# Projection worked in chunks of 768 columns instead of whole batches

**Profile.** How to read it: one execution, slowest core, us unless ns; L and a number is a source line. 1 busy time by engine, 2 the same in 40 slices (tenths; PEclk the granted TensorE clock), 3 DMA queues, 4 the chain that set the end, 5 groups by cost and what they waited for, 6 DMA issues and landing times. The chain is left out here.

```text
span 20633.3 us, 235759 instructions
## 1 busy us (share of the span) xinstructions
PE 15358.4 (74%) x59692; PEld 5861.5 (28%) x59692; DVE 17645.7 (86%) x14540; ACT 11475.0 (56%) x16181; POOL 15968.9 (77%) x5612
## 2 busy tenths in 40 slices
PE   5567766667676777777667766677776699989999
PEld 3311111111111111111111111111111355556666
DVE  4399999999999999999999999999999322248988
ACT  6656666666666666666666666666666211125555
POOL 3399999999999999999999999999999433314444
PEclk8766666666666666666666666666666799999999
DMA  3377777777777777777777777777777233323333
GB/s 162 144 179 174 179 177 176 177 174 179 178 175 178 174 179 178 175 180 174 178 178 175 178 174 179 177 175 178 175 180 176 89 110 114 109 83 114 112 113 111
DMA packets 1422037, 3296.41 MB, mean 160 GB/s; under 512 B 293106, under 2 KB 516101, under 8 KB 1377285
## 3 DMA queue, kind: packets, MB, share of 16 engines
q1 hardware_dynamic: 1420548, 3279.76, 60.9%
HBM read 2555.89 MB, written 700.71 MB: 158 GB/s over the span
## 5 line engine op out<-in xcount | busy, mean ns | idle before, releaser
L662 POOL TENSOR_TENSOR dbu<-du,bb 128x1536 f32<-128x1536 f32 x3072 | 10534.1, 3442 | 1023.1 <-DVE h L766 1003.3
L766 DVE TENSOR_TENSOR_SCAN h<-psum_da,dbu 128x768 f32<-128x768 f32 (+1 forms) x6144 | 10475.7, 1740 | 193.4 <-ACT psum_da L572 167.5
L572 ACT ACTIVATE psum_da<-delta,a_neg 128x768 f32<-128x768 f32 x6144 | 5516.9, 903 | 5005.3 <-DVE h L766 4953.4
L773 DVE TENSOR_TENSOR h<-h,psum_c 128x1536 f32<-128x1536 f32 x2304 | 3976.4, 1726 | 1.0 <-PE psum_c L409 1.0
L426 PE MATMUL psum_y<-h,fold 128*32 128x384 f32 x24576 | 3650.7, 704 | 1.4 <-DVE h L773 1.1
L409 PE MATMUL psum_c<-parts,pick 96*128 96x384 bf16 x2304 | 997.1, 433 | 3284.3 <-DVE h L773 3283.4
L670 POOL TENSOR_TENSOR h<-h,cb 128x1536 f32<-128x1536 f32 x768 | 2438.3, 3175 | 0.0
L1235 PE MATMUL proj_psum<-proj_y,proj_w 128*128 128x384 f32 x6144 | 1991.3, 487 | 17.2 <-ACT proj_y L1312 17.2
L409 PEld LDWEIGHTS psum_c<-parts,pick 96*128 96x128 bf16 x2304 | 233.3, 101 | 5578.5 <-DVE h L773 5484.9
L1279 DVE SCALAR_TENSOR_TENSOR proj_xin<-proj_psum,proj_bias,proj_xin 128x768 f32<-128x768 f32 x192 | 195.4, 1018 | 1550.2 <-PE proj_psum L1235 1507.5
L417 PE MATMUL psum_y<-u,diag_d 128*128 128x384 f32 x1536 | 1113.2, 879 | 531.6 <-DVE z L781 531.6
(11 more groups left out here) (240 smaller groups left out, 20401.5 us busy)
## 6 DMA issues: line engine op xcount, KB each, us to landing
delta<-delta_spill SPq DMA_DIRECT2D x1536, 384.0 KB, 6.9
du<-delta_spill SPq DMA_DIRECT2D x1536, 384.0 KB, 12.5
bb<-bc_spill SPq DMA_DIRECT2D x6144, 96.0 KB, 2.5
delta_spill<-delta SPq DMA_DIRECT2D x384, 384.0 KB, 2.7
delta_spill<-du SPq DMA_DIRECT2D x384, 384.0 KB, 3.2
cb<-bc_spill SPq DMA_DIRECT2D x1536, 96.0 KB, 2.4
xs<-normed_input SPq DMA_DIRECT2D x640, 192.0 KB, 3.3
norm_x<-in_x SPq DMA_DIRECT2D x64, 1152.0 KB
```

The lines of the kernel that those rows point to most:

```text
L572: act.activation(psum_da[k % DA_RING][:, 1:LC + 1], delta4[k // DS % 2][:, b, :], ACT.Exp, scale=a_neg[:, g * DB + b:g * DB + b + 1]).then ...
L662: pool.tensor_tensor(dbu[k // 2 % DBU_RING][:, :, 1:LC + 1], du4[k // DS % 2][:, b:b + 2, :], spread(bb[g][:], 2, LC), ALU.mult).then_inc( ...
L766: dve.tensor_tensor_scan(hk[:, t:LC + 1], psum_da[k % DA_RING][:, t:LC + 1], dbu[k // 2 % DBU_RING][:, k % 2, t:LC + 1], 0.0, ALU.mult, AL ...
L773: dve.tensor_tensor(h[:, g * DB:(g + 1) * DB, t:t + HB], h[:, g * DB:(g + 1) * DB, t + 1:t + 1 + HB], spread(psum_c[:, 0:HB], DB, HB), ALU ...
```

**Old kernel.**

| | us |
|---|---|
| time before, median of 3 (20628.57 to 20643.65) | 20634.94 |
| the profiled execution's own time | 20635.09 |
| its span in the profile | 20633.3 |
| PE busy over the span | 15358.4 (74%) |
| DVE busy over the span | 17645.7 (86%) |
| POOL busy over the span | 15968.9 (77%) |
| ACT busy over the span | 11475.0 (56%) |
| products of the projection (L1235), PE busy | 1991.3 |

**Task.**

```python
def _ln(x, g, b, eps=1e-05):
    mu = x.mean(-1, keepdims=True)
    var = ((x - mu) ** 2).mean(-1, keepdims=True)
    return (x - mu) / jnp.sqrt(var + eps) * g + b
...
ym = ym.reshape(B, N_CHUNKS, L, dm).transpose(0, 2, 1, 3).reshape(B, L, C)
ym = _ln(ym, ln_gamma, ln_beta)
out = jnp.einsum('blc,oc->blo', ym, proj_w) + proj_b
return out.transpose(0, 2, 1).reshape(B, proj_w.shape[0], H, W)
...
x = x + _L0_conv_ref(_gn(x), L0_conv_ln_gamma, L0_conv_ln_beta, ...)
```

**Change tried.** The unit of the projection's loop is now one chunk of 768 positions of all 1024 channels (8 tiles of 128 x 768) instead of a batch. Three such chunks have a place in memory (`TRIO = 3`). The norm of chunk e + 1 runs beside the 8 units of chunk e, with the mean behind unit 1 of it and the variance behind unit 4; TensorE waits at the start of a chunk for the norm of that chunk. Ahead of the loop one chunk is normed instead of three. Chunk e + 2 is loaded when the products of chunk e - 1 are done, in 8 transfers of 384 KB in place of 8 of 1152 KB for a batch. The first chunk's load is issued ahead of the constants and the weights, the second's behind them. There are four residual slots instead of three. In the diff, some renamed indices are left out.

```diff
-NORM_AT = 5
-NORM_STEP = 6
+MEAN_AT, ADD_AT, MORE_AT, VAR_AT = 1, 2, 3, 4
+TRIO = 3
 
...
-        UNITS = NT * CH
-        SLOTS = 3
+        UNITS = 2 * CH
+        SLOTS = 4
         ADDS = NT - 1
...
-        y = [[sb(f"y{j}_{k}", [P, L]) for k in range(NT)] for j in range(2)]
+        y = [[sb(f"y{j}_{k}", [P, LC]) for k in range(NT)] for j in range(TRIO)]
...
         @block.sync
         def _(sp):
+            def load(i, e):
+                sp.wait_ge(s_mm, i * (UNITS * NT) + ((e - TRIO + 1) * NT + CREDIT))
+                for k in range(NT):
+                    sp.dma_start(y[e % TRIO][k][:], rows(src, i, e, k)).then_inc(s_y[e % TRIO], 16)
+
+            def residual(i, q):
+                e, m = divmod(q, NT)
+                sp.dma_start(xin[q % SLOTS][:], part(res, i, e, m)).then_inc(s_x[q % SLOTS], 16)
+
+            load(0, 0)
             for t, s in ((ones[:], d["ones"]), (bias[:], d["proj_b"]), (gamma[:], d["gamma"]), (beta[:], d["beta"])):
                 sp.dma_start(t, s).then_inc(s_w, 16)
-
-            def load(n, j):
-                sp.wait_ge(s_mm, n * UNITS + (CREDIT - UNITS))
-                for k in range(NT):
-                    sp.dma_start(y[j][k][:], src[bass.ds(n * NT + k, 1), :, :].rearrange("a p t -> (a p) t")).then_inc(s_y[j], 16)
-
-            def free(n, q):
-                return s_st[q % SLOTS], n * (UNITS // SLOTS * 16) + (q // SLOTS + 1) * 16
-
-            def residual(n, q):
-                m, c = divmod(q % UNITS, CH)
-                sp.dma_start(xin[q % SLOTS][:], res[bass.ds(n * NT + (q // UNITS * NT + m), 1), :, c * LC:(c + 1) * LC]
-                             .rearrange("a p t -> (a p) t")).then_inc(s_x[q % SLOTS], 16)
-
-            load(0, 0)
             for k in range(NT):
                 sp.dma_start(w[:, k, :], d["proj_t"][k * P:(k + 1) * P, :]).then_inc(s_w, 16)
+            load(0, 1)
             for q in range(2):
                 residual(0, q)
 
             def body(i, last):
-                for j in range(2):
-                    n = i * 2 + j
-                    if not (last and j == 1):
-                        load(n + 1, 1 - j)
-                    for q in range(UNITS):
-                        m, c = divmod(q, CH)
-                        ready = s_ev, n * UNITS + (q + 1 + CREDIT)
-                        if not (last and j == 1 and q + 2 >= UNITS):
-                            wait_for(sp, ready, free(n, q + 2))
-                            residual(n, q + 2)
+                for e in range(UNITS):
+                    if not (last and e + 2 >= UNITS):
+                        load(i, e + 2)
+                    for m in range(NT):
+                        q = e * NT + m
+                        ready = s_ev, i * (UNITS * NT) + (q + 1 + CREDIT)
+                        if not (last and q + 2 >= UNITS * NT):
+                            r = (q + 2) % SLOTS
+                            wait_for(sp, ready, (s_st[r], i * (UNITS * NT // SLOTS * 16) + ((q + 2) // SLOTS + 1) * 16))
+                            residual(i, q + 2)
                         else:
                             wait_for(sp, ready)
-                        sp.dma_start(dst[bass.ds(n * NT + m, 1), :, c * LC:(c + 1) * LC].rearrange("a p t -> (a p) t"),
-                                     xin[q % SLOTS][:]).then_inc(s_st[q % SLOTS], 16)
+                        sp.dma_start(part(dst, i, e, m), xin[q % SLOTS][:]).then_inc(s_st[q % SLOTS], 16)
 
...
+            mean(0, 0)
+            variance(0, 0)
...
-                for j in range(2):
-                    n = i * 2 + j
-                    pe.wait_ge(s_af, n * (CH * NT) + (CH * NT + CREDIT))
-                    for q in range(UNITS):
-                        m, c = divmod(q, CH)
-                        pe.wait_ge(s_ev, n * UNITS + (q - 1 + CREDIT))
+                for e in range(UNITS):
+                    pe.wait_ge(s_af, i * (UNITS * NT) + (e * NT + NT + CREDIT))
+                    for m in range(NT):
+                        q = e * NT + m
+                        pe.wait_ge(s_ev, i * (UNITS * NT) + (q - 1 + CREDIT))
                         for k in range(NT):
                             for a in range(2):
-                                t = c * LC + a * HB
-                                ins = pe.matmul(psum[q % 2][:, a, 0:HB], w[:, k, m * P:(m + 1) * P], y[j][k][:, t:t + HB],
+                                ins = pe.matmul(psum[q % 2][:, a, 0:HB], w[:, k, m * P:(m + 1) * P], y[e % TRIO][k][:, a * HB:(a + 1) * HB],
                                                 start=(k == 0), stop=(k == NT - 1))
                         ins.then_inc(s_mm, 1)
-                        if not (last and j == 1):
-                            if chunk(q, 0) is not None:
-                                mean(n + 1, chunk(q, 0))
-                            if chunk(q, 3) is not None:
-                                variance(n + 1, chunk(q, 3))
+                        if not (last and e + 1 == UNITS):
+                            if m == MEAN_AT:
+                                mean(i, e + 1)
+                            if m == VAR_AT:
+                                variance(i, e + 1)
 
...
-            for c in range(CH):
-                centre(0, 0, c)
-                add_squares(0, c, range(ADDS))
+            centre(0, 0)
+            add_squares(0, 0, range(ADDS))
 
             def body(i, last):
-                for j in range(2):
-                    n = i * 2 + j
-                    for q in range(UNITS):
-                        m, r = q // CH, q % SLOTS
-                        dve.wait_ge(s_mm, n * UNITS + (q + 1 + CREDIT))
-                        dve.wait_ge(s_x[r], n * (UNITS // SLOTS * 16) + (q // SLOTS + 1) * 16)
+                for e in range(UNITS):
+                    for m in range(NT):
+                        q = e * NT + m
+                        r = q % SLOTS
+                        dve.wait_ge(s_mm, i * (UNITS * NT) + (q + 1 + CREDIT))
+                        dve.wait_ge(s_x[r], i * (UNITS * NT // SLOTS * 16) + (q // SLOTS + 1) * 16)
                         xr = halves(xin[r][:])
                         dve.scalar_tensor_tensor(out=xr, in0=banks(psum[q % 2]), scalar=bias[:, m:m + 1], in1=xr,
                                                  op0=ALU.add, op1=ALU.add).then_inc(s_ev, 1)
-                        if not (last and j == 1):
-                            if chunk(q, 0) is not None:
-                                centre(n + 1, 1 - j, chunk(q, 0))
-                            if chunk(q, 1) is not None:
-                                add_squares(n + 1, chunk(q, 1), range(0, 4))
-                            if chunk(q, 2) is not None:
-                                add_squares(n + 1, chunk(q, 2), range(4, ADDS))
+                        if not (last and e + 1 == UNITS):
+                            if m == MEAN_AT:
+                                centre(i, e + 1)
+                            if m == ADD_AT:
+                                add_squares(i, e + 1, range(0, 4))
+                            if m == MORE_AT:
+                                add_squares(i, e + 1, range(4, ADDS))
 
...
-            for c in range(CH):
-                norm(0, 0, c)
+            norm(0, 0)
 
             def body(i, last):
-                for j in range(2):
-                    if not (last and j == 1):
-                        for c in range(CH):
-                            norm(i * 2 + j + 1, 1 - j, c)
+                for e in range(1, UNITS + 1):
+                    if not (last and e == UNITS):
+                        norm(i, e)
 
...
+                        pool.wait_ge(s_y[e % TRIO], i * (UNITS // TRIO * 16 * NT) + (e // TRIO + 1) * 16 * NT)
```

More of the change, by code:

```diff
@@ L1132, in project @@
         s_w, s_eps = sem("weights_loaded"), sem("eps_set")
-        s_y = [sem(f"y{j}_loaded") for j in range(2)]
+        s_y = [sem(f"y{j}_loaded") for j in range(TRIO)]
         s_x = [sem(f"x{r}_loaded") for r in range(SLOTS)]
@@ L1139, in project @@
         s_xn, s_af = sem("normed"), sem("scaled")
-        def cut(t, c):
-            return t[:, c * LC:(c + 1) * LC]
         def halves(t):
@@ L1148, in banks, with part, rows @@
             return t[:, :, 0:HB]
-        def chunk(q, after):
-            c, r = divmod(q - NORM_AT - after, NORM_STEP)
-            return c if r == 0 and 0 <= c < CH else None
+        def part(ap, i, e, k):
+            b, c = divmod(e, CH)
+            return ap[bass.ds(i * (2 * NT) + (b * NT + k), 1), :, c * LC:(c + 1) * LC].rearrange("a p t -> (a p) t")
+        def rows(ap, i, e, k):
+            b, c = divmod(e, CH)
+            flat = ap.rearrange("n p t -> (n p) t")
+            return flat[bass.ds(i * (2 * NT * P) + (b * NT + k) * P, P), c * LC:(c + 1) * LC]
         ctx.callback(clear_semaphores, nc, sems)
@@ L1181, in body @@
             def body(i, last):
-                for j in range(2):
-                    n = i * 2 + j
```

(119 more changed lines are left out.)

**Forecast.** TensorE was taken to bound the projection from first to last product, behind a nearly idle start. Two norms (100.5 us) plus the first load (15) less returning matmuls (5) gave 110 us saved: 20524 us, range 20508 to 20545.

**Effect.** About level: a run takes 0.49% less time than it did.

| | us |
|---|---|
| before, median of 5 on the same chip | 20634.94 (20628.57 to 20643.65) |
| after, median of 5 | 20536.47 (20527.70 to 20538.27) |
| ratio after to before, 95% interval | 0.9951 (0.9937 to 0.9966) |
| the profiled execution after, its span | 20536.47, 20534.7 |

The change takes about 98 us away. The forecast sum was 110 us, so the first question of the profile is where each part went. The span is cut at marks that both traces have: the first memset of VectorE in the projection (the stage's start), the first and the last product, and the first operation of the gated stage behind its constants (`gate_smax`).

What follows compares the result with a forecast made beforehand.

Steps and rivals of the forecast that it cites:

- The forecast sum: Projection stage: 100.5 us for two norms plus 15 for the first load, less 5 for added matmuls, gives 110 us saved.
- a shorter start: Ahead of the projection's first product, where TensorE does nearly nothing: two norms leave and the first load shrinks.
- 100.5 us for two norms: Ahead of the first product: two of the three norms of 50.3 us each leave the start, saving 100.5 us.
- 15 us for the first load: Projection's start: loading 3.1 MB takes about 7.5 us plus some 2 us latency instead of 24.7, some 15 us saved.
- the loop keeps its pace: Projection's loop: after the variance behind unit 4, 31 us are left for about 19 us of norm work.
- 5 us more for the mean and variance matmuls of two chunks: Projection's loop: two more chunks' mean and variance matmuls return, 8 records for each chunk, costing 5 us.
- The way to a slower kernel that it named: Projection's loop: norms missing their chunk cost 10 us at each of 23 boundaries, giving 20755 us; chance of slower 0.02.
- residuals wait less behind smaller loads: Projection's loop: loads come in smaller bursts, so residuals wait less; no size given.
- The stages stand behind barriers, so only the projection's stretch moves.: Whole kernel: barriers separate the stages, so only the projection's time changes; no change counted for other stages.

**Why the prediction was right, and which part it lacked.**

The prediction was 20524 us, 20508 to 20545; measured were 20536.47. The direction, the main mechanism (a shorter start) and the range held; one step failed. Point by point:

- It said that TensorE stands nearly idle ahead of the first product and that this start is what shortens, by 100.5 us for two norms and 15 us for the first load. The start went from 178.0 to 62.3 us, 115.7 us less, and this is the main cause of the outcome. With two norms put back ahead of the first product in the changed kernel, and every other part of the change kept, the first product came 103.3 us later. That kernel took 20688.31 us, 50 us more than the one before, because its gated stage was 59.0 us longer; without these its span of 20688.4 us would be 4 us under that of the kernel before (20633.3), so of the gain of 98 us nearly nothing was left. With the first load alone cut in the kernel before, the first product came 12.8 us earlier. The term of 15 us was right partly by luck: from the load's issue to the first tile sum it went from 24.7 to 11.0 us, 13.7 less and not 15, and another 1.7 us came from issuing the load ahead of the four constants, which the sum didn't have.
- It said that the loop keeps its pace, with 5 us more for the mean and variance matmuls of two chunks. The loop went from 2038.1 to 2042.1 us. TensorE waited for a norm once in 24 chunks, at the start (each later norm was ready 13.6 us early), and was busy for all of a 300 us window at full clock. The way to a slower kernel that it named, a norm that misses its chunk, did not come about.
- It said that residuals wait less behind smaller loads. VectorE's waits for them in the loop fell from 42.7 us to none; the time didn't change by it, as TensorE bounds the loop.
- The step that failed is its first: "The stages stand behind barriers, so only the projection's stretch moves." The gated stage behind it, with the same instructions on the same data, went from 2310.3 and 2312.8 us to 2321.8 and 2320.5 in two profiles each, 7.7 to 11.5 us longer, and this is nearly all of what the sum of 110 us had too much (the kernel gained 98). At each of the 13 ends of the stage's loop TensorE stands idle shortly behind the jump back, with nothing in the profile that it waits for, which is read as running out of instructions: for 24.2 us in all before, 29.6 after. And TensorE stood at 1.2 GHz for 314.8 us of the stage instead of 289.6. The two tiles around the break took 73.7 us before and 74.7 after, times 13 rounds 13 us in those profiles (10 in the second ones). Behind the change the break stands after 15 matmul records of its line of code instead of 17. Changing nothing but the number of instructions on TensorE ahead of that stage moved it: one matmul more in the kernel before gave 16 records and 74.3 us, one fewer in the kernel after 16 and 74.2, and the eight matmuls of two more norms put the break before the line, with 53.7 us of waits, 78.7 us for the two tiles and a stage of 2369.3 us.
- What is shown only in part: that the place of the code moves the break, and with it the time of the two tiles around it, is shown; that it makes the whole stage longer is not. The edits by one matmul met halfway between the kernels, and the whole times moved by an amount that their intervals don't separate. One matmul more in the kernel after put the break after 13 records, with waits of 32.2 us, and yet its stage took 2311.7 us, as in the kernel before, with the clock at 1.2 GHz for 291.0 us only. Over all ten profiles the stage's length goes with that time, from 2310.3 us at 289.6 to 2369.3 at 375.9. Away from the break a tile takes 33.1 us without a fall of the clock and 34.7 with one; why the clock falls in one such tile and not in the next stays open.

**What to carry to other kernels.**

When a loop is bound by one engine and fed by a chain of norms or loads, look at what the first round waits for, and make the piece that must be ready first as small as the loop's slack allows: here three norms of 50.3 us ahead of the first product became one, and the loop hid the rest, with 13.6 us to spare in each chunk. Expect a later stage with a hardware loop to move by some us when an earlier stage gains or loses instructions, even if its own code is untouched. Before such a difference is put down to an edit, compare in both traces the "issue" waits behind the loop's jump, the record after which they come, and the time at 1.2 GHz.

**What the runs showed of the hardware.**

- TensorE and VectorE each stood idle once per round of a loop whose body is long, with nothing in the profile that they waited for. VectorE did so for 77 us in 13 rounds or for 2.5 us, by where its code stands: 19 memsets more on it, in an earlier stage, and nothing else changed, took it from 2.5 to 78.4 us. TensorE's waits ranged from 24.2 to 53.7 us in ten profiles.
- The more instructions an edit put ahead of the stage, the fewer records TensorE had behind the jump before the break, and by and large the longer it then waited: 1.9 to 2.0 us a round after 17 records of the line, 2.0 and 2.3 after 16, 2.2 to 2.3 after 15, 2.4 to 2.5 after 13, 4.1 before the first.
- Behind 129 of the 130 breaks, of 1.3 to 4.6 us, the granted clock stood at 1.2 GHz for a part of the next 10 us, so that a short wait came with a cost beyond its own length: with two norms more the 48 records behind it took 10.53 us, against 5.58 in other tiles. The one break without a fall was of 1.9 us, and its two tiles took 69.6 us, where the other twelve pairs of that profile took 73.2 to 76.0.
- In the 260 tiles of the loop away from the break, one fall of the clock, of 3.4 us at 1.2 GHz, made a tile of 33.1 us one of 34.7, always at the same place of its code.
